# An FFN expert layer: second product, combine and output scatter by halves of 128 rows

## The chip, the cores and the metric

The kernel runs on one core of one Trainium2 chip. The metric is device microseconds of one execution, from the first to the last instruction on that core, as a median over several executions.

## What is computed

```python
x = x + gnn(layernorm(x), adj)             # x: 4096 x 256, adj: 4096 x 4096
x = x + ffn(layernorm(x))

# ffn: 8 experts, the best 2 per token; F = 1024, D = 256
logits = flat @ router_w + router_b
top_vals, top_idx = top_k(softmax(logits), 2)        # weights scaled to sum 1 -> comb
hidden = relu(einsum('td,edf->etf', flat, w1) + b1)
eout   = einsum('etf,efd->etd', hidden, w2) + b2
out    = einsum('te,etd->td', comb, eout)
```

The first part (the product with the adjacency matrix) fills the chip until about 560 us. The change touches only the second part, the experts, and what starts and ends it.

## The kernel before

Each token goes to two experts, so there are 8192 rows to work on. They are sorted by expert into a table in HBM (`xs`), padded so that each expert's rows make whole **tiles** of 256 rows, two halves of 128. There are 32 tiles or more (`FULL_TILES`) and at most 39 (`EXPERT_TILES`); how many are used depends on the routing, is counted on the chip (`tiles_used`) and read into a register. With the given inputs it is 36, tiles 0 to 35. Tiles 0 to 7 are written out, 8 to 31 run in loops of four, and 32 to 38 stand each in a branch that asks whether the tile is used (`has(s)`, line 324).

For a tile `s` the work goes like this:

- SyncE (`take`) loads its rows, transposed, into `x_t`. It waits first for `scattered`, so that an older tile's list of row numbers (`meta`) is no longer needed.
- TensorE, `first_product` (line 515): 48 matmuls into `h_ps`, four PSUM banks. ScalarE applies the ReLU and writes the high part of `h_hl` (lines 571 and 580), VectorE the low part (`split_hidden`, line 614, two instructions).
- TensorE, `second_product` (line 534): 48 matmuls into `y_ps`, 24 for each half of 128 rows. The order on TensorE is second product of tile `s - 2`, first product of tile `s`, second product of `s - 1`, and so on. Where tiles have run out, the last two second products stand back to back.
- VectorE, `combine` (lines 625 and 630): one `scalar_tensor_tensor` over both halves reads `y_ps`, scales it and adds the bias `b2_all`; then one `tensor_scalar` per half multiplies by the gate. It stands in the order of VectorE behind `split_hidden` of the next tile.
- GpSimd, `scatter` (line 662): one indirect DMA per half adds the rows to `out` in HBM. Before a tile's scatter, GpSimd waits until every scatter of the tile before has landed (`scattered`), since two tiles can add to the same row.

`y_ps` is 2 x 2 x 256 fp32 values per partition, two PSUM banks. Before, the first index is the parity `u` of the tile: both halves of a tile share a bank, and the next tile has the other. The semaphores count tiles: `product2` rises once per second product, `y1_ready` once per `scalar_tensor_tensor`, `y_ready` once per tile. TensorE waits for `y1_ready >= s - 1`, which says that tile `s - 2`, the last one in the same bank, has been read.

At the start, the second product of tile 0 waits also for `x2_ready` (the last reader of the memory that `y_ps` takes over), and `combine` of tile 0 waits for the DMA of `b2_all`, which SyncE can send only when the first part has ended. VectorE has the routing tables between the first tiles (`dve_tables`), and SyncE the ends of the experts' regions to clear (`clear_end`, eight DMAs) between `take` of tiles 9 and 10.

At the end GpSimd waits for all scatters: once for the first 32 tiles, and then in seven more branches, one per tile from 32 to 38, each of which waits and counts up `pool_waited` if its tile is used. Then the program's closing drain (line 55) runs on each engine, and the engines meet.

Of the kernel before, what the change touches and what calls it, by code (L numbers as in the profile page):

```python
# [5 lines left out]
ALU = mybir.AluOpType  # L6
# [23 lines left out]
def is_static(v):  # L30
    return isinstance(v, int)
# [10 lines left out]
def gnn_moe_kernel(nc, x, adj, router_w, router_b, w1, b1, w2, b2, out):  # L42
# [12 lines left out]
    with ctx:  # L55
# [445 lines left out]
        def pe_experts(pe, after_first, after_second):  # L501
            pe.wait_ge(full_routed, 1)

            def first_product(s, r, experts_of):
                e = tile_e(pe, s, experts_of)
                pe.wait_ge(w_resident, e + 1)
                pe.wait_ge(x_landed[r], landed(s, r))
                for f in range(FC):
                    if f % 2 == 0:
                        wait(pe, relu_ready, (s - 1) * FC + f + 2)  # L510
                    o = h_ps[:, f, :]
                    n = 0
                    for wh, xh in ((0, 0), (0, 1), (1, 0)):
                        for c in range(DC):
                            m = nc.tensor.matmul(o, w_res[:, bass.ds(e, 1), 0, wh, c * F + f * P:c * F + (f + 1) * P  # L515
                                                          ].rearrange("p o f -> p (o f)"),
                                                 x_t[:, r, xh * DC + c, :], start=(n == 0), stop=(n == 3 * DC - 1))
                            n += 1
                    if f % 2 == 1:
                        m.then_inc(product1, 1)  # L520

            def second_product(s, u, experts_of):
                e = tile_e(pe, s, experts_of)
                if is_static(s) and s < 2:
                    pe.wait_ge(x2_ready, NT - 1 + s)
                if is_static(s) and s == 0:
                    pe.wait_ge(w_parted, 4 * E)
                pe.wait_ge(h_lo_ready, s * 2 + 2)
                wait(pe, y1_ready, s - 1)
                for half in range(2):  # L530
                    n = 0
                    for f in range(FC):
                        for hh, wh in ((0, 0), (1, 0), (0, 1)):
                            m = nc.tensor.matmul(y_ps[:, u, half, :], h_hl[u][:, hh, f, half * P:(half + 1) * P],  # L534
                                                 w_res[:, bass.ds(e, 1), 1, wh, f * D:(f + 1) * D].rearrange("p o d -> p (o d)"),
                                                 start=(n == 0), stop=(n == 3 * FC - 1))
                            n += 1
                m.then_inc(product2, 1)

            def step(s, r, has, experts_of):  # L540
                if not is_static(s) or s >= 2:
                    with has(s - 2):
                        second_product(s - 2, r % 2, experts_of)
                    if is_static(s):
                        after_second(s - 2)
                with has(s):
                    first_product(s, r, experts_of)

            has = experts_looped(pe, step, after_first)
            for s in (EXPERT_TILES - 2, EXPERT_TILES - 1):  # L550
                with has(s):
                    second_product(s, s % 2, tile_expert)

        def act_experts(act, after):
# [9 lines left out]
            def hidden(s, u, part, experts_of):  # L564
                e = tile_e(act, s, experts_of)
                for f in range(part * FC // 2, (part + 1) * FC // 2):
                    if f % 2 == 0:
                        act.wait_ge(product1, s * (FC // 2) + f // 2 + 1)
                    if f % (FC // 2) == 0:
                        wait(act, h_lo_ready, (s - 1) * 2 + f // (FC // 2) + 1)  # L570
                    nc.scalar.activation(h_f[:, f, :], h_ps[:, f, :], ACT.Relu, bias=b1s[:, bass.ds(e, 1), f],  # L571
                                         scale=ch[:, bass.ds(e, 1)]).then_inc(relu_ready, 1)
                    if f % (FC // 2) == FC // 2 - 1:
                        act.wait_ge(relu_ready, s * FC + f + 1)
                        if f < FC // 2:
                            wait(act, product2, s - 1)
                            if is_static(s) and s == 1:
                                act.wait_ge(w_parted, 4 * E)
                        fs = slice(f + 1 - FC // 2, f + 1)
                        nc.scalar.activation(h_hl[u][:, 0, fs, :], h_f[:, fs, :], ACT.Copy).then_inc(h_hi_ready, 1)  # L580
# [13 lines left out]
        def dve_experts(dve, after):  # L594
# [3 lines left out]
            def share(s, r, experts_of):  # L598
# [1 line left out]
                u = r % 2  # L600
                e = tile_e(dve, s, experts_of)
                dve.wait_ge(exp_ready, s + 1)
                wait(dve, y_ready, s - 1)
                V.tensor_scalar(gate_den[:, u, :], gap_exp[:, u, :], 1.0, None, ALU.add).then_inc(gate_steps, 1)
                V.tensor_tensor(gate_num[:, u, :].rearrange("p (h o) -> p h o", o=1), meta[:, r, :, :].bitcast(F32)[:, :, bass.ds(e + 1, 1)],
                                gap_exp[:, u, :].rearrange("p (h o) -> p h o", o=1), ALU.max).then_inc(gate_steps, 1)
# [9 lines left out]
            def combine(s, u, experts_of):  # L616

                e = tile_e(dve, s, experts_of)
                dve.wait_ge(product2, s + 1)
                if is_static(s) and s == 0:  # L620
                    dve.wait_ge(b2_loaded, 16)
                    for b in range(2):
                        dve.wait_ge(xhl_stored[b], 16 * (LATE // 2))
                wait(dve, scattered, (s - 1) * 32)
                V.scalar_tensor_tensor(y[u], y_ps[:, u, :, :], c2[:, bass.ds(e, 1)],
                                       spread(b2_all[:, bass.ds(e, 1), :], [P, 2, D]), ALU.mult, ALU.add).then_inc(y1_ready, 1)
                dve.wait_ge(y1_ready, s + 1)
                dve.wait_ge(gate_steps, s * 3 + 3)
                for half in range(2):
                    m = V.tensor_scalar(y[u][:, half, :], y[u][:, half, :], gate_den[:, u, half:half + 1], gate_num[:, u, half:half + 1],  # L630
                                        ALU.mult, ALU.mult)
                m.then_inc(y_ready, 1)

            def step(s, r, has, experts_of):
                if is_static(s) and s == 2:
# [15 lines left out]
        def pool_experts(pool, after):  # L651
# [4 lines left out]
            def scatter(s, r):  # L656
                u = r % 2
                wait_apart(pool, meta_landed[r], meta_came(s, r))
                wait_apart(pool, scattered, s * 32)
                wait_apart(pool, y_ready, s + 1)  # L660
                for half in range(2):
                    nc.gpsimd.indirect_dma_start(out[:, :], bass.IndirectOffsetOnAxis(ap=meta[:, r, half, 0:1], axis=0),  # L662
                                                 y[u][:, half, :], None, compute_op=ALU.add).then_inc(scattered, 16)

# [1 line left out]
                with has(s):  # L666
                    scatter(s, r)

            has = experts_looped(pool, step, after)
            pool.wait_ge(scattered, FULL_TILES * 32)  # L670
            for s in range(FULL_TILES, EXPERT_TILES):
                with has(s):
                    pool.wait_ge(scattered, (s + 1) * 32)
                    pool.sem_inc(pool_waited, 1)

        block = ctx.enter_context(nc.Block())

# [880 lines left out]
```

## Time and profile before

| | us |
|---|---|
| median of 3 runs | 956.41 |
| lowest, highest | 956.37, 957.28 |
| the profiled execution | 957.77 |
| its span, first to last instruction | 955.9 |
| TensorE busy in it | 892.1 |
| VectorE, ScalarE, GpSimd busy | 653.5, 626.7, 351.6 |

The mean granted clock is 0.986 of full speed. A row of a timeline gives an instruction's start and duration in us from the span's start, and in brackets how long its engine had been idle and what released it. A row of the chain of waits gives a step on the way back from the last instruction: its start, its length and what it is. "POOLq", "PEldq" and the like are the sequencers of the engines, which handle branches, loads of registers and semaphores.

### The profile page before, as it was taken

The page shows a single profiled execution, that of the slowest core. Times are in us where ns is not written, and L with a number is a line of the kernel's source. Part 1 is how long each engine was busy: PE and PEld are TensorE (multiplying, and loading weights), DVE is VectorE, ACT ScalarE, POOL GpSimd, SP SyncE. Part 2 cuts the span into 40 slices and gives each one's busy share as a digit, 9 for nine tenths or more (in the row PEclk, how much of TensorE's full clock was granted, in tenths as well). Part 3 has the DMA queues.
Part 4 walks back from the last instruction along what each step waited for, and adds up shares of the span by engine and source line. Part 5 has one row for each costly group of instructions (what it writes and reads, how often), then busy time and mean ns, then how long its engine had stood idle before and what let it go on. Part 6 is the DMA issues. An engine that isn't in the chain of part 4 may idle for free.

```text
span 955.9 us, 22646 instructions
## 1 busy us (share of the span) xinstructions
PE 892.1 (93%) x6795; PEld 793.9 (83%) x6796; DVE 653.5 (68%) x1369; ACT 626.7 (66%) x1120; POOL 351.6 (37%) x261
## 2 busy tenths in 40 slices
PE   0689999999999999999998999999999999999993
PEld 0579988988888888889887878888888888888883
DVE  5867879899899998998998765554444444444441
ACT  5677777777777777778775566565556655655660
POOL 4401233344533533435334362563223322322332
PEclk9989999999999999999998999999999999999997
DMA  6965766686667666865763779546333433333352
GB/s 238 243 250 214 266 222 220 225 302 239 219 250 272 251 221 231 291 248 207 262 227 131 236 193 321 152 84 148 49 51 52 55 47 56 49 51 50 52 77 29
DMA packets 114207, 166.90 MB, mean 175 GB/s; under 512 B 62752, under 2 KB 102240, under 8 KB 106336
## 3 DMA queue, kind: packets, MB, share of 16 engines
q1 hardware_dynamic: 91568, 139.81, 43.9%
q0 software_dynamic: 13440, 18.36, 11.5%
q10 hardware_dynamic: 9136, 7.91, 2.5%
q8 instruction: 36, 0.59, 0.2%
q14 instruction: 27, 0.22, 0.1%
HBM read 112.13 MB, written 43.70 MB: 163 GB/s over the span
## 4 chain that ended last, share of the span: by engine, by line
PE 69%; DVE 10%; ACT 8%; issue 8%; DMA 2%; SPq 1%; ACTq 1%; POOL 0%; DVEq 0%; POOLq 0%
PE h_ps L515 18%; PE y_ps L534 17%; PE acc_ps L1444 17%; PE acc_ps L1449 9%; PE tr_ps L1429 7%; DVE adj_tiles L1140 3%; ACT inc_hi L936 3%; ACT mask L924 3%; DVE inc_lo L1155 2%; DVE second L1272 1%; PE lg_ps L1473 1%; DVE stats L1108 1%; ACT w_junk L984 1%; PE ep_ps L1464 1%; DMA x_t<-expert_rows 1%
## 5 line engine op out<-in xcount | busy, mean ns | idle before, releaser
L1444 PE MATMUL acc_ps<-cur,inc_hi 128*128 128x512 f32 x1024 | 374.9, 403 | 5.0 <-DVE inc_lo L1155 5.0
L1449 PE MATMUL acc_ps<-cur,inc_lo 128*128 128x256 f32 x1024 | 294.1, 292 | 15.9 <-DVE inc_lo L1155 15.8
L571 ACT ACTIVATE h_f<-h_ps,b_scaled,relu_scale 128x256 f32<-128x256 f32 x288 | 141.9, 559 | 141.6 <-PE h_ps L515 140.6
L1444 PEld LDWEIGHTS acc_ps<-cur,inc_hi 128*128 128x128 f32 x1024 | 196.7, 192 | 45.5 <-DVE inc_lo L1155 6.7
L1449 PEld LDWEIGHTS acc_ps<-cur,inc_lo 128*128 128x128 f32 x1024 | 197.6, 193 | 19.9 <-DVE inc_lo L1155 18.4
L1140 DVE SCALAR_TENSOR_TENSOR adj_tiles<-mask,rinv,adj_tiles 128x1024 f32<-128x1024 uint8 x128 | 203.5, 1590 | 0.0
L515 PE MATMUL h_ps<-x_t,w_resident 128*128 128x256 f16 x1728 | 194.6, 273 | 1.0 <-DMA x_t<-expert_rows 1.0
L1155 DVE TENSOR_TENSOR inc_lo<-tr_ps,inc_hi 128x1024 fp32r<-128x1024 f32 x128 | 155.8, 1217 | 56.7 <-ACT inc_hi L936 56.5
L534 PE MATMUL y_ps<-w_resident,h_hl 128*128 x1728 | 194.4, 273 | 0.0
L515 PEld LDWEIGHTS h_ps<-x_t,w_resident 128*128 x1728 | 168.5, 98 | 21.3 <-issue 1.4
L534 PEld LDWEIGHTS y_ps<-w_resident,h_hl 128*128 128x128 f16 x1728 | 168.7, 98 | 19.9
L614 DVE TENSOR_TENSOR h_hl<-h_f,h_hl 128x1024 f16<-128x1024 f32 x72 | 88.3, 1226 | 138.5 <-ACT h_hl L580 138.5
L936 ACT ACTIVATE inc_hi<-tr_ps 128x1024 fp32r<-128x1024 f32 x128 | 130.1, 1017 | 41.5 <-PE tr_ps L1429 41.5
L1429 PE MATMUL tr_ps<-ident,adj_tiles 128*128 128x128 f32 x1024 | 136.6, 278 | 15.9 <-DVE adj_tiles L1140 15.9
L924 ACT ACTIVATE mask<-adj_tiles,mask_bias 128x1024 uint8<-128x1024 f32 x128 | 145.9, 1140 | 0.0
L1429 PEld LDWEIGHTS tr_ps<-ident,adj_tiles 128*128 128x128 f32 x1024 | 121.3, 143 | 29.0 <-DVE adj_tiles L1140 18.9
L830 POOL TENSOR_TENSOR tok<-tok 128x256 f32<-128x256 f32 x32 | 30.4, 950 | 218.0 <-ACT tok L943 218.0
L662 POOL DMA_INDIRECT out_dram<-y_odd,meta x36 | 56.5, 1569 | 125.2 <-DVE y_odd L630 96.0
L662 POOL DMA_INDIRECT out_dram<-xhl,meta x36 | 57.8, 1605 | 119.5 <-DVE xhl L630 108.7
L847 POOL DMA_INDIRECT expert_rows<-rows,slot_i x56 | 75.3, 1345 | 15.7 <-issue 15.5
L580 ACT ACTIVATE h_hl<-h_f 128x1024 f16<-128x1024 f32 x72 | 76.1, 1057 | 2.3
L823 POOL TENSOR_TENSOR w_parts<-w_in,w_parts 128x1024 f16<-128x1024 f32 x28 | 69.0, 2476 | 10.0 <-ACT w_parts L1002 9.8
(159 smaller groups left out, 596.6 us busy)
## 6 DMA issues: line engine op xcount, KB each, us to landing
adj_tiles<-in_adj_dram SPq DMA_DIRECT2D x32, 2048.0 KB, 8.2
w_in<-in_L_ffn_w_dram SPq DMA_DIRECT2D x16, 1024.0 KB, 10.7
split_weights<-w_parts SPq DMA_DIRECT2D x14, 1024.0 KB, 8.0
w_resident<-split_weights SPq DMA_DIRECT2D x7, 2048.0 KB, 10.8
x_in<-in_x_dram SPq DMA_DIRECT2D x8, 512.0 KB, 4.9
tok<-in_x_dram SPq DMA_DIRECT2D x32, 128.0 KB, 7.9
out_dram<-tok ACTq DMA_DIRECT2D x32, 128.0 KB, 1.8
rows<-token_inputs SPq DMA_DIRECT2D x7, 514.0 KB, 8.1
```

Source lines behind the costliest of these rows:

```text
L515: m = nc.tensor.matmul(o, w_res[:, bass.ds(e, 1), 0, wh, c * F + f * P:c * F + (f + 1) * P].rearrange("p o f -> p (o f)"), x_t[:, r, xh * ...
L534: m = nc.tensor.matmul(y_ps[:, u, half, :], h_hl[u][:, hh, f, half * P:(half + 1) * P], w_res[:, bass.ds(e, 1), 1, wh, f * D:(f + 1) * D]. ...
L571: nc.scalar.activation(h_f[:, f, :], h_ps[:, f, :], ACT.Relu, bias=b1s[:, bass.ds(e, 1), f], scale=ch[:, bass.ds(e, 1)]).then_inc(relu_rea ...
L614: V.tensor_tensor(h_hl[u][:, 1, fs, :], h_f[:, fs, :], h_hl[u][:, 0, fs, :], ALU.subtract).then_inc(h_lo_ready, 1)
L662: nc.gpsimd.indirect_dma_start(out[:, :], bass.IndirectOffsetOnAxis(ap=meta[:, r, half, 0:1], axis=0), y[u][:, half, :], None, compute_op= ...
L924: nc.scalar.activation(mask[:, u % 2, cols], adj_t[:, u % 4, cols], ACT.Sign, bias=mask_bias[:, 0:1], scale=MASK_SCALE, accum_out=cnt4[:, ...
L936: nc.scalar.activation(inc_hi[:, g % 2, :], tr_ps[:, g % 2, :], ACT.Copy).then_inc(hi_ready, 1)
L1140: nc.vector.scalar_tensor_tensor(a, mask[:, u % 2, g * GW:(g + 1) * GW], rinv[:, u % 2:u % 2 + 1], a, ALU.mult, ALU.add, accum_out=deg4[:, ...
L1155: nc.vector.tensor_tensor(inc_lo[:, g % 2, :], tr_ps[:, g % 2, :], inc_hi[:, g % 2, :].bitcast(F32), ALU.subtract).then_inc(lo_ready, 1)
L1429: m = nc.tensor.transpose(tr_ps[:, g % 2, j * P:(j + 1) * P], adj_t[:, u % 4, (g * GJ + j) * P:(g * GJ + j + 1) * P], ident[:])
L1444: return nc.tensor.matmul(acc, inc_hi[:, g % 2, j * P:(j + 1) * P], cur[:, jc, :, :].rearrange("p h d -> p (h d)"), start=(jc == 0), stop= ...
L1449: return nc.tensor.matmul(acc[:, 0:D], inc_lo[:, g % 2, j * P:(j + 1) * P], cur[:, jc, 0, :], start=False, stop=False)
```

## The change

The halves become the unit. `y_ps` gets the half as its first index, so each half has its own PSUM bank, and the two parities of tiles share it. The last matmul of each half raises `product2`; `combine` handles a half as soon as `product2` says so, with a `scalar_tensor_tensor` of 128x256 and then its `tensor_scalar`; `y1_ready` and `y_ready` rise once per half; and GpSimd waits for each half's `y_ready` ahead of that half's DMA. Since a bank now also holds the tile before, TensorE waits ahead of each half for `y1_ready` of the same half of tile `s - 1`, in place of tile `s - 2`. At tile 0 both banks are written at once, so it waits for `x2_ready >= NT` there, and tile 1 no longer does. At the end GpSimd reads the used count into a register and waits once for 32 times that count; the seven branches are gone.

```diff
             def second_product(s, u, experts_of):
-                if is_static(s) and s < 2:
-                    pe.wait_ge(x2_ready, NT - 1 + s)
+                if is_static(s) and s == 0:
+                    pe.wait_ge(x2_ready, NT)
...
                 pe.wait_ge(h_lo_ready, s * 2 + 2)
-                wait(pe, y1_ready, s - 1)
                 for half in range(2):
+                    wait(pe, y1_ready, (s - 1) * 2 + half + 1)
...
-                            m = nc.tensor.matmul(y_ps[:, u, half, :], h_hl[u][:, hh, f, half * P:(half + 1) * P],
+                            m = nc.tensor.matmul(y_ps[:, half, u, :], h_hl[u][:, hh, f, half * P:(half + 1) * P],
...
-                m.then_inc(product2, 1)
+                    m.then_inc(product2, 1)
...
             def combine(s, u, experts_of):
-                dve.wait_ge(product2, s + 1)
...
                 wait(dve, scattered, (s - 1) * 32)
-                V.scalar_tensor_tensor(y[u], y_ps[:, u, :, :], c2[:, bass.ds(e, 1)],
-                                       spread(b2_all[:, bass.ds(e, 1), :], [P, 2, D]), ALU.mult, ALU.add).then_inc(y1_ready, 1)
-                dve.wait_ge(y1_ready, s + 1)
                 dve.wait_ge(gate_steps, s * 3 + 3)
                 for half in range(2):
-                    m = V.tensor_scalar(y[u][:, half, :], y[u][:, half, :], gate_den[:, u, half:half + 1], gate_num[:, u, half:half + 1],
-                                        ALU.mult, ALU.mult)
-                m.then_inc(y_ready, 1)
+                    dve.wait_ge(product2, s * 2 + half + 1)
+                    V.scalar_tensor_tensor(y[u][:, half, :], y_ps[:, half, u, :], c2[:, bass.ds(e, 1)],
+                                           b2_all[:, bass.ds(e, 1), :].rearrange("p o d -> p (o d)"), ALU.mult, ALU.add).then_inc(y1_ready, 1)
+                    dve.wait_ge(y1_ready, s * 2 + half + 1)
+                    V.tensor_scalar(y[u][:, half, :], y[u][:, half, :], gate_den[:, u, half:half + 1], gate_num[:, u, half:half + 1],
+                                    ALU.mult, ALU.mult).then_inc(y_ready, 1)
...
             def scatter(s, r):
                 wait_apart(pool, scattered, s * 32)
-                wait_apart(pool, y_ready, s + 1)
                 for half in range(2):
+                    wait_apart(pool, y_ready, s * 2 + half + 1)
...
-            has = experts_looped(pool, step, after)
-            pool.wait_ge(scattered, FULL_TILES * 32)
-            for s in range(FULL_TILES, EXPERT_TILES):
-                with has(s):
-                    pool.wait_ge(scattered, (s + 1) * 32)
-                    pool.sem_inc(pool_waited, 1)
+            experts_looped(pool, step, after)
+            used = pool.value_load(tiles_used[0:1, 0:1], min_val=FULL_TILES, max_val=EXPERT_TILES)
+            wait_apart(pool, scattered, used * 32)
```

Two other waits (ScalarE's and VectorE's on `product2` and `y_ready`) only count in halves now and wait for the same event. After the change the scatter stands at line 661 and the `scalar_tensor_tensor` at line 627.

The first place is the end of GpSimd's program. Before, behind the last tile's two DMAs (`meta_landed2` belongs to tile 38), stand a wait and a jump per tile; the pair of the last two rows is there seven times in all:

```order
L662 DMA out_dram<-xhl,meta 4352x256 [waits meta_landed2,scattered,y_ready]
L662 DMA out_dram<-xhl,meta 4352x256
L666 UNCONDITIONAL_BRANCH
L324 COMPARE_AND_BRANCH [waits scattered]
L672 UNCONDITIONAL_BRANCH [waits scattered]
```

After, each DMA waits for its own half, and the used count is loaded ahead of a single wait:

```order
L661 DMA out_dram<-xhl,meta 4352x256 [waits meta_landed2,scattered,y_ready]
L661 DMA out_dram<-xhl,meta 4352x256 [waits y_ready]
L665 UNCONDITIONAL_BRANCH
L669 TENSOR_LOAD tiles_used
L669 ISA x2
L774 REGISTER_ALU
L55 UNCONDITIONAL_BRANCH [waits scattered]
```

What moved there: seven branches went, a register load came, and the wait for the last landing has only the closing jump behind it.

The second place is VectorE's `combine` of one of the last tiles. Before, one instruction of 512 columns waits for the whole second product:

```order
L489 ISA x2
L625 ISA [waits scattered,product2]
L625 SCALAR_TENSOR_TENSOR y_odd<-y_ps,out_scale,b_all 128x512
L630 TENSOR_SCALAR y_odd<-y_odd,gate_den,gate_num 128x256 [waits gate_steps,y1_ready]
L630 TENSOR_SCALAR y_odd<-y_odd,gate_den,gate_num 128x256
L648 UNCONDITIONAL_BRANCH
```

After, there are two pairs, and the second one has its own wait:

```order
L489 ISA x2
L627 ISA [waits product2,gate_steps,scattered]
L627 SCALAR_TENSOR_TENSOR y_odd<-y_ps,out_scale,b_all 128x256
L630 TENSOR_SCALAR y_odd<-y_odd,gate_den,gate_num 128x256 [waits y1_ready]
L627 SCALAR_TENSOR_TENSOR y_odd<-y_ps,out_scale,b_all 128x256 [waits product2]
L630 TENSOR_SCALAR y_odd<-y_odd,gate_den,gate_num 128x256 [waits y1_ready]
L647 UNCONDITIONAL_BRANCH
```

So the first half's two instructions now stand ahead of the wait for the second half's product.

The third place is TensorE at the second product of tile 1, behind the last router product. Before:

```order
L1473 MATMUL lg_ps<-rw,xnT 128x8
L489 TENSOR_LOAD full_expert
L489 ISA x2
L534 ISA [waits h_lo_ready,x2_ready]
L534 MATMUL y_ps<-w_resident,h_hl 128x256 x2
```

After:

```order
L1469 MATMUL lg_ps<-rw,xnT 128x8
L489 TENSOR_LOAD full_expert
L489 ISA x2
L534 ISA [waits y1_ready,h_lo_ready]
L534 MATMUL y_ps<-w_resident,h_hl 128x256 x2
```

Tile 1 had no wait for VectorE's reading before; now it waits for the first half of `combine` of tile 0. In this product and all later ones the 25th matmul, the first of the second half, also carries a wait for `y1_ready`; in the loops one register operation at most has come in ahead of it.

## Rows read from the trace of the kernel before

**Rows 1.** The page, its first part: busy us, share, instructions.

```profile
PE 892.1 (93%) x6795; PEld 793.9 (83%) x6796; DVE 653.5 (68%) x1369; ACT 626.7 (66%) x1120; POOL 351.6 (37%) x261
```

**Rows 2.** TensorE's waits, 575 us to the end: us in total, times, longest.

```profile
PE h_ps L515 <- DMA x_t<-expert_rows: 1.0, 1, 1.0
```

**Rows 3.** The chain that ended last, from 900 us: start, us, what.

```profile
930.27 5.25 PE y_ps L534 x48
...
939.87 3.73 DMA out_dram<-xhl,meta
...
943.74 0.75 issue
```

**Rows 4.** The timeline from 925 us to the end.

```profile
932.84 1.23 DVE L614 TENSOR_TENSOR h_hl<-h_f,h_hl 128x1024 f16<-128x1024 f32 x1 [1.68 <-ACT h_hl L580]
935.69 0.75 DVE L625 SCALAR_TENSOR_TENSOR xhl<-y_ps,out_scale,b_all 128x512 f32<-128x512 f32 x1 [1.63 <-PE y_ps L534]
936.48 0.74 DVE L630 TENSOR_SCALAR xhl<-xhl,gate_den,gate_num 128x256 f32<-128x256 f32 x2
938.01 1.55 POOL L662 DMA_INDIRECT out_dram<-xhl,meta  x1 [7.07 <-DVE xhl L630]
...
944.48 1.55 POOL L662 DMA_INDIRECT out_dram<-y_odd,meta  x1 [3.06 <-DMA out_dram<-xhl,meta]
946.34 1.55 POOL L662 DMA_INDIRECT out_dram<-y_odd,meta  x1 [0.30 <-issue]
```

**Rows 5.** Lines 674, 324, 55 from 944 us: duration ns min/median/max, first and last start.

```profile
L674 POOLq EVENT_SEMAPHORE  x4: 17/17/17, 945.3 to 950.2; - x4
...
L324 POOLq COMPARE_BRANCH  x10: 34/45/53, 944.7 to 950.6; - x10
...
L55 POOLq EVENT_SEMAPHORE  x2: 17/17/17, 955.7 to 955.8; - x2
...
L55 POOLq DRAIN  x1: 4968/4968/4968, 950.7 to 950.7; - x1
```

**Rows 6.** Lines 1164, 625, 630 and 323, whole span, same columns.

```profile
L1164 DVE SCALAR_TENSOR_TENSOR tok<-acc_ps,rdeg,tok x32: 466/475/484, 63.9 to 562.4; 128x256 f32<-128x256 f32 x32
...
L625 DVE SCALAR_TENSOR_TENSOR y_odd<-y_ps,out_scale,b_all x18: 749/751/752, 590.1 to 940.9; 128x512 f32<-128x512 f32 x18
...
L630 DVE TENSOR_SCALAR y_odd<-y_odd,gate_den,gate_num x36: 404/410/414, 590.9 to 942.0; 128x256 f32<-128x256 f32 x36
...
L323 POOLq TENSOR_LOAD <-tiles_used x1: 514/514/514, 906.9 to 906.9; - x1
```

**Rows 7.** The timeline of the experts' start, 575 to 642 us.

```profile
582.96 0.75 DVE L625 SCALAR_TENSOR_TENSOR xhl<-y_ps,out_scale,b_all 128x512 f32<-128x512 f32 x1 [1.97 <-DMA b_all<-in_L_ffn_b_dram]
582.99 5.40 PE L534 MATMUL y_ps<-w_resident,h_hl 128*128 x48
...
632.83 0.75 DVE L625 SCALAR_TENSOR_TENSOR y_odd<-y_ps,out_scale,b_all 128x512 f32<-128x512 f32 x1 [0.44 <-issue]
...
635.17 1.61 POOL L662 DMA_INDIRECT out_dram<-y_odd,meta  x1 [2.76 <-DVE y_odd L630]
```

**Rows 8.** The chain that ended last, 640 to 720 us.

```profile
637.09 3.77 DMA out_dram<-y_odd,meta
...
657.52 4.89 DMA x_t<-expert_rows
...
662.84 5.43 PE h_ps L515 x48
```

**Rows 9.** The timeline again, GpSimd and VectorE at once near 600 us.

```profile
599.01 1.60 POOL L662 DMA_INDIRECT out_dram<-y_odd,meta  x1 [9.43 <-DMA out_dram<-xhl,meta]
...
600.12 0.73 DVE L630 TENSOR_SCALAR xhl<-xhl,gate_den,gate_num 128x256 f32<-128x256 f32 x2
```

**Rows 10.** TensorE at a second product in a loop: sequencer, then engine.

```profile
L534 PEldq FUSED_REGOPS  x16: 46/46/60, 740.6 to 742.7; - x16
...
741.47 3.77 PE L534 MATMUL y_ps<-w_resident,h_hl 128*128 x33
```

More of the change, by code:

```diff
@@ L575, in hidden @@
                         if f < FC // 2:
-                            wait(act, product2, s - 1)
+                            wait(act, product2, (s - 1) * 2)
                             if is_static(s) and s == 1:
@@ L602, in share @@
                 dve.wait_ge(exp_ready, s + 1)
-                wait(dve, y_ready, s - 1)
+                wait(dve, y_ready, (s - 1) * 2)
                 V.tensor_scalar(gate_den[:, u, :], gap_exp[:, u, :], 1.0, None, ALU.add).then_inc(gate_steps, 1)
```

## The prediction

> **What bounds the kernel now.** I read the page's engine shares first, then TensorE's waits in the stage that the change touches, then the chain of waits at the end. TensorE is busy 93% of the span [rows 1]. From 575 us on it waits for anything just once, 1.0 us, for the input rows of tile 10 [rows 2]; otherwise first and second products follow each other without a gap, 5.24 us each. So in the stage of the experts nothing that VectorE or GpSimd do faster can shorten the time while TensorE runs. There remain two places. One is the **tail**: TensorE's chain gives way at about 940.8 us, and the span ends at 955.9 us. The last 15 us are combine, scatter, landing and closing. The other is the single wait near 662 us, which hangs on a scatter through SyncE.
>
> **The tail as it is.** The second product of tile 34 ends at 930.27 + 5.25 = 935.52 [rows 3]. Combine starts at 935.69, 0.17 later, and ends at 936.48 + 0.74 = 937.22; GpSimd starts the first scatter at 938.01, 0.79 later [rows 4]. The second starts at 939.87 and lands 3.73 us after that, at 943.60 [rows 3]. Tile 35 is ready at about 942.5, but its scatter must wait for that landing, which is the wait that ends last; it starts at 944.48, 0.88 after the landing, and its second half at 946.34, 1.86 after the first [rows 4]. That one has landed when line 674 runs for the last time, at 950.2; branches follow until 950.6, and a drain of 4.97 us from 950.7 closes the program [rows 5].
>
> **The tail after, step by step.** (1) The first half of tile 34 is complete on TensorE at 930.27 + 2.62 = 932.89. VectorE is still in split_hidden of tile 35 until 932.84 + 1.23 = 934.07 [rows 4], so combine of this half starts there. (2) Its price: the trace has a scalar_tensor_tensor of 128x256 out of PSUM, 0.475 us, and the tensor_scalar at 0.41 us [rows 6]; with 0.04 between the two that is 0.93 us, so the half is ready at 935.00. (3) GpSimd starts 0.79 later, at 935.79, and can start the second half at 935.79 + 1.86 = 937.65. The second half is ready at 935.69 + 0.93 = 936.62, and 0.79 later is 937.41, so GpSimd's own pace decides: 937.65. (4) It lands at 937.65 + 3.73 = 941.38, in place of 943.60, so 2.22 us earlier. (5) Tile 35's halves are ready at 938.14 + 0.17 + 0.93 = 939.24 and at 941.86, the first ahead of that landing and the second ahead of GpSimd's next turn, so the landing still decides, and everything behind it moves by **2.22 us**. As long as a scatter must wait for the scatter before it, this is all the earlier start can give.
>
> (6) The seven branches: only those behind the last landing lie on the path. Between 950.2 and 950.7 there are three, some 0.165 us each (950.24, 950.41, 950.57 by the span of the rows) [rows 5]. After, one jump is left, which I price as one branch: a gain of 0.33, between nothing, if the drain ends when it does for a reason of its own, and 0.5. The new load of the count takes 0.51 us [rows 6] and some 0.3 of register work; it runs on GpSimd's sequencer between the last DMA's issue and its landing 3.8 us later, and costs nothing while that landing is later than the load. Tail in all: **2.55 us**, between 1.3 (a GpSimd that is held up, below, and no gain from branches) and 2.8.
>
> **What the change adds.** *Steady state, tiles 8 to 33.* VectorE does 2 x 0.475 in place of 0.751 us [rows 6], 0.2 more per tile, and idles 1.6 to 1.7 us ahead of each combine [rows 4]; behind the waiting second half stand share and split_hidden of the next tile, which wait for ScalarE longer than that. So: nothing. TensorE has a new wait ahead of its second half. It asks for a reading of the tile before that ended a whole first product (5.24 us) earlier. The trace doesn't show a wait inside a second product; the nearest row is the register work at its entry, 16 pieces from 740.6 on, when the first matmul starts only at 741.47 [rows 10]: the sequencer is 0.9 us ahead, and one more piece of 0.05 us doesn't use that up. I take 0, between 0 and 0.05 per tile, 1.3 us in all for 26 tiles.
>
> *Back-to-back products of tiles 34 and 35.* TensorE's second product of 35 waits for the first half of 34 to be read: 934.07 + 0.475 = 934.55, against a start at 935.52. Nothing. The second half is read by 936.2 and is wanted at 938.1.
>
> *The start.* The second product of tile 1 starts at 582.99, and combine of tile 0 at 582.96, since the bias came late [rows 7]. Now the product waits for that combine's first half: 582.96 + 0.475 = 583.44, plus a restart of TensorE. The row for a restart is the wait for tile 10: rows landed at 657.52 + 4.89 = 662.41, matmul at 662.84, 0.43 [rows 8]; the lower end is 0.1, one register step. So TensorE, and all behind it, moves by **0.55 to 0.88 us later**. This doesn't reach the end as it is, since TensorE waits 1.0 us near 662 anyway [rows 2]. What decides there is the landing of tile 10's rows, and that hangs on the scatter of tile 5, whose second half starts at 637.09 and lands 3.77 later [rows 8]; SyncE then needs until 662.41 for its other errands. Combine of tile 5 stands at 632.83, its scatter at 635.17 [rows 7]. With everything 0.55 to 0.88 later: combine at 633.38 to 633.71, first half ready 0.93 later, scatter 0.82 after that (as before: 635.17, with the tile ready at 632.83 + 0.79 + 0.73 = 634.35) at 635.13 to 635.46, second half 1.92 later (637.09 less 635.17) at 637.05 to 637.38. That is 0.04 earlier to 0.29 later than before. TensorE's wait shrinks, and tile 10 starts about **0.1 us later** (between 0.6 earlier, were the new wait free, and 0.5 later).
>
> Sum: 2.55 - 0.1 = **2.45 us**. The profiled execution was 957.77 us (span 955.9), so it should become 955.3; the same off the median of the runs, 956.41, gives **953.95 us**.
>
> **The rivals.**
>
> *GpSimd and VectorE get into each other's way* (one of the two waits for the other). In the new tail the second half's tensor_scalar, 936.2 to 936.6, falls into the descriptor work of the first half's scatter, 935.79 to 937.34; before, VectorE was idle there. If VectorE had to wait until GpSimd is done, the second half would be ready at 937.34 + 0.41 = 937.75, its scatter would start at 938.54 in place of 937.65, and 0.9 of the 2.22 would be gone: 954.85 us. Against it: near 600 us two such tensor_scalars start at 600.12, in the middle of a scatter from 599.01 to 600.61, and take 0.73 as elsewhere; the scatter takes 1.60 in place of 1.55 [rows 9]. The Trainium skill's page "SBUF — State Buffer", section "Who interferes with whom", says that tensor_scalar can run in a mode that takes the port which VectorE shares with GpSimd, and that whoever issues first blocks the other for the whole instruction. By that rule the time would be this rival's; the row speaks against it, and I keep 1 in 10.
>
> *The start is paid in full.* If the scatter of tile 5 moves by more than the 1.0 us wait can hide, or the bias comes later, the loss passes through one to one: 0.55 to 0.9 us, 954.6 to 954.9. Chance 0.12.
>
> *The end doesn't move*: the drain or the meeting of the engines waits for something other than the last landing, so that an earlier landing only lengthens the drain. Its 4.97 us, from 950.7 to 955.7 [rows 5], are not explained by any row, which speaks for it; that it starts as soon as the last branch is done speaks against it. Time: 956.4, no change. Chance 0.08.
>
> *Slower: a hole in the second product.* If the new wait in its middle made TensorE's sequencer fall back so far that the array runs dry, each of 36 tiles would pay. It takes 2.45 + 1.9 = 4.35 us to end slower by over 0.2%, so 0.12 us per tile, all of the 0.9 us lead of rows 10 and a bit. Time then 958.3 or more. For it: TensorE is the bound with no gap in which to hide it. Against it: the wait has been fulfilled 5 us earlier, and the order has one register operation more at most. Chance 0.06.
>
> *The scatters don't really split* (GpSimd still starts the first half only when both are ready): then only the quicker second half counts, 937.22 - 936.62 = 0.6 us. The order shows a wait per DMA, so I give that no chance of its own.
>
> **How the numbers follow.** 0.2% of the time, 1.9 us, is about what a measurement of this kernel can tell from no change; faster by more means under 954.5. The forecast has 0.64, all of it faster. The GpSimd rival, 0.10, is within 0.2%; the paid start, 0.12, straddles the bound, a third of it faster; the unmoved end, 0.08, within; the hole, 0.06, slower. That makes 0.68 faster, 0.26 within, 0.06 slower. The range goes from 953.0 (the wait at 662 us shrinks and the branches give all) to 956.0 (GpSimd held up and 1.3 us of small holes), and leaves out the unmoved end, the hole and a little below.
>
> **What would show it.** In the profile after: TensorE's wait for tile 10 under 0.6 us and a new one of 0.55 to 0.9 us near 583, released by VectorE; no other wait of TensorE from 575 us on, and 5.24 us per product still; two scalar_tensor_tensor of some 0.475 us per tile; at the end, the scatter of tile 35 some 2.3 us earlier behind TensorE's last product, and one branch between the last landing and the drain, itself still 4.97. A drain that is longer, a tensor_scalar of over 1 us in the tail, or gaps in second products would make it wrong.

## The result, and the profile after

| | us |
|---|---|
| predicted, with range | 953.95 (953.0 to 956.0) |
| the changed kernel, median of 7 runs | 953.46 (951.2 to 954.1) |
| the kernel before, beside it, median of 7 runs | 956.91 (956.36 to 957.71) |
| ratio, with 95% interval | 0.9959 (0.9948 to 0.997) |
| the profiled execution | 952.75, span 951.0 |

The ratio times the 956.41 us from which the prediction started is 952.5 us: the sign and the size are as forecast, but the time lies below the range, and the gain is 3.9 us where 2.45 was worked out. Where does the rest come from? Three stretches of the two profiles answer. I cut each span at the first product of tile 0 and at the last second product; these times are worked out from the matmul records of each trace.

| profile | tile 0 begins | last second product begins | end | from tile 0 to the last product | behind it |
|---|---|---|---|---|---|
| before | 560.86 | 935.34 | 955.93 | 374.49 | 20.58 |
| after | 558.05 | 932.82 | 951.00 | 374.76 | 18.18 |

The tail gave 2.40 us, the stage of the experts cost 0.27. Sum 2.13 us: that is the prediction's part. The other 2.81 us lie ahead of tile 0, where the diff changes nothing.

**The tail.** The timeline of the changed kernel from 931 us on (start, duration, engine, line, operation; in brackets the idle time before it and what ended it); combine and the scatters answer to [rows 4]:

```profile
931.96 0.41 DVE L630 TENSOR_SCALAR xhl<-xhl,gate_den,gate_num 128x256 f32<-128x256 f32 x1
933.02 0.48 DVE L627 SCALAR_TENSOR_TENSOR xhl<-y_ps,out_scale,b_all 128x256 f32<-128x256 f32 x1 [0.64 <-PE y_ps L534]
933.17 1.55 POOL L661 DMA_INDIRECT out_dram<-xhl,meta  x1 [7.07 <-DVE xhl L630]
933.54 0.41 DVE L630 TENSOR_SCALAR xhl<-xhl,gate_den,gate_num 128x256 f32<-128x256 f32 x1
935.07 1.55 POOL L661 DMA_INDIRECT out_dram<-xhl,meta  x1 [0.35 <-issue]
...
939.79 1.55 POOL L661 DMA_INDIRECT out_dram<-y_odd,meta  x1 [3.16 <-DVE y_odd L630]
941.64 1.55 POOL L661 DMA_INDIRECT out_dram<-y_odd,meta  x1 [0.30 <-issue]
```

The first scatter of tile 34 starts at 933.17, 0.36 us behind the start of the last second product; before it was 938.01 - 935.34 = 2.67. It starts 0.8 us after its tensor_scalar, as worked out, and goes while TensorE is still at work. The tensor_scalar at 933.54 lies wholly inside it and takes 0.41 us. The row at 939.79 names VectorE as what released the scatter of tile 35, but VectorE's first half of that tile was ready at 936.81. What ended last was the landing of tile 34 at 938.90, 0.89 us ahead of the start, and the chain of waits (start, length, what) still goes through it, as in [rows 3]:

```profile
931.45 0.49 DVE xhl L627
...
931.96 0.42 DVE xhl L630
...
933.17 0.83 POOL out_dram L661
...
935.07 3.83 DMA out_dram<-xhl,meta
...
941.64 1.55 POOL out_dram L661
```

The end, as in [rows 5] (line 775 is the wait for the used count, line 55 the closing; duration ns min/median/max, then first and last start):

```profile
L775 POOLq EVENT_SEMAPHORE  x1: 17/17/17, 945.7 to 945.7; - x1
```

```profile
L55 POOLq DRAIN  x1: 4968/4968/4968, 945.8 to 945.8; - x1
```

The last row lands at 945.69, and the drain starts at 945.80: 0.11 us, where 0.59 stood before (950.14 to 950.72). The drain is 4.968 us long as before, to the nanosecond.

**The start.** TensorE's waits from 572 us to the end, which answer to [rows 2] (us in total, times, longest):

```profile
PE h_ps L515 <- DMA x_t<-expert_rows: 0.5, 1, 0.5
PE y_ps L534 <- DVE xhl L627: 0.4, 1, 0.4
```

The wait of 1.0 us has become 0.5, and the new one is there. The timeline around it, answering to [rows 7]:

```profile
580.03 0.48 DVE L627 SCALAR_TENSOR_TENSOR xhl<-y_ps,out_scale,b_all 128x256 f32<-128x256 f32 x1 [1.85 <-DMA b_all<-in_L_ffn_b_dram]
...
580.77 3.45 PE L534 MATMUL y_ps<-w_resident,h_hl 128*128 x30 [0.44 <-DVE xhl L627]
...
632.37 1.61 POOL L661 DMA_INDIRECT out_dram<-y_odd,meta  x1 [3.46 <-DVE y_odd L630]
```

TensorE starts 0.26 us after the combine's first half (580.51 to 580.77). By the first product's clock this second product begins 0.58 us later than before (22.72 in place of 22.14 us after tile 0's start). The scatter of tile 5 starts at 632.37 - 558.05 = 74.32, where it was 635.17 - 560.86 = 74.31. Tile 10's first product, at 660.13 in the timeline and 662.84 in [rows 8], begins 102.08 us after tile 0's, against 101.98: 0.10 later.

**Steady state.** All products from tile 11 to the end of the loop follow each other in 5.24 us, as before. The two scalar_tensor_tensor of a tile take 0.48 each:

```profile
L627 DVE SCALAR_TENSOR_TENSOR xhl<-y_ps,out_scale,b_all x36: 466/483/485, 580.0 to 933.0; 128x256 f32<-128x256 f32 x36
```

**Ahead of tile 0.** The busy time by windows (window, length, then busy us and instructions of TensorE, its weight loads, VectorE, ScalarE, GpSimd; PEclk, DMA share, GB/s). The kernel before:

```profile
50.00:54.00 4.00, 2.12 (x9) 1.53 (x8) 1.98 (x5) 3.77 (x7) 0.00 (x0) 0.88 0.89 365
54.00:58.00 4.00, 3.14 (x14) 2.98 (x15) 2.09 (x5) 2.56 (x5) 0.00 (x0) 0.57 1.07 436
...
518.00:522.00 4.00, 2.33 (x8) 2.04 (x9) 3.97 (x11) 0.00 (x0) 0.15 (x1) 0.58 0.81 246
522.00:526.00 4.00, 4.00 (x19) 3.44 (x18) 2.14 (x4) 0.80 (x2) 0.25 (x1) 0.57 1.01 352
```

The changed kernel:

```profile
50.00:54.00 4.00, 2.85 (x9) 1.96 (x7) 2.12 (x5) 3.77 (x7) 0.00 (x0) 0.59 0.86 352
54.00:58.00 4.00, 3.28 (x22) 3.00 (x23) 2.96 (x5) 2.43 (x5) 0.00 (x0) 1.00 1.03 422
...
518.00:522.00 4.00, 3.98 (x16) 3.47 (x16) 3.97 (x9) 0.00 (x0) 0.00 (x0) 0.63 0.99 294
522.00:526.00 4.00, 4.00 (x28) 3.53 (x27) 1.51 (x4) 2.82 (x5) 1.41 (x2) 1.00 1.08 424
```

In both, TensorE runs at the lower of its levels (1.2 GHz, a granted clock of 0.5; the upper one, 2.4 GHz, is 1.00) for some stretches near 50 and near 520 us, each time after it had been partly idle; a PEclk of 0.57 is the mean of both levels in that window. In the changed kernel's profile these stretches come to an end earlier: from 54 us it does 22 matmuls in 4 us where the kernel before does 14, from 522 us 28 where it does 19. By the starts of the same matmuls in both traces the changed kernel is 0.14 us ahead before the first of these places and 1.5 behind it, gains 1.3 more at the second, and is 2.81 ahead at tile 0. Whether the change brought that about, or chance, the two profiles can't tell.

### The profile page after: what moved, and what is told of

The parts are those of the page before. It is cut to its first block, busy times and chain, and to the rows that moved or that the text cites. A ratio compares the mean times of both kernels' runs of the same rounds, so it can differ in the third digit from the quotient of the medians.

```text
span 951.0 us, 22761 instructions
## 1 busy us (share of the span) xinstructions
PE 890.2 (94%) x6795; PEld 792.3 (83%) x6796; DVE 662.7 (70%) x1405; ACT 626.8 (66%) x1120; POOL 350.7 (37%) x261
## 4 chain that ended last, share of the span: by engine, by line
PE 66%; DVE 10%; ACT 8%; issue 8%; SPq 3%; DMA 2%; ACTq 1%; POOL 0%; DVEq 0%; POOLq 0%
PE acc_ps L1440 17%; PE y_ps L534 16%; PE h_ps L515 16%; PE acc_ps L1445 9%; PE tr_ps L1425 7%; DVE adj_tiles L1136 3%; ACT inc_hi L932 3%; ACT mask L920 3%; DVE inc_lo L1151 2%; SPq L346 2%; DVE second L1268 1%; PE lg_ps L1469 1%; DVE stats L1104 1%; ACT w_junk L980 1%; DMA b_all<-in_L_ffn_b_dram 1%
```

## The experiments

Theory A: the change gives what was worked out, some 2.2 to 2.45 us behind the start of tile 0, and the place of the half-clock stretches is a matter of the single execution. Theory B: the changed program makes the first part quicker too, although no instruction of that part was changed. Each kernel below ran beside the kernel before.

**The kernel before, once more** (no edit).

> The kernel before, unchanged, against itself. The profile after the change shows 951.0 us against 955.9: 2.8 us of it lie ahead of the first expert tile (first product at 558.05 in place of 560.86), where no instruction changed; 2.4 lie behind the last second product. Theory A (stretches at half clock fall by chance on busy or idle stretches of TensorE in the first part): the two copies differ by under 0.1%, but single executions of the same kernel spread by 1 to 3 us, and the first product of tile 0 starts anywhere from 558 to 561 us. Theory B (the changed program itself makes the first part faster): this kernel starts its first expert tile at 560.5 to 561.5 us again, and its times stay within 956.3 to 957.8.

Measured: 956.42 us (954.55 to 958.33, 12 runs), ratio 0.9994 (0.9984 to 1.0003); tile 0 begins at 561.34, from there to the end 395.23 us (395.07 in the first profile). So the part from tile 0 on is steady to 0.2 us, while the runs of one kernel spread over 3.8.

**The changed kernel, three times more** (no edit), in three comparisons.

> The changed kernel once more, beside the copy of before on the same chip. Theory A: the stretch from the first product of tile 0 to the end of the span is 393.0 us as in the first profile (before 395.1), so 2.1 us shorter; the first part differs from profile to profile without a sign, and the ratio comes out at 0.9975 (2.0 to 2.6 us). Theory B: the first part is again 1 us or more shorter, and the ratio is 0.996 or less.

> The changed kernel, unaltered, on the chip and beside the runs on which the other three stand, as their measure. Theory 1 (the change gives 2.2 to 2.5 us behind the first tile and nothing ahead of it): ratio to the kernel before 0.9972 to 0.9980; from the first product of tile 0 to the end 392.8 to 393.1 us, whenever the first product of tile 0 begins. Theory 2 (the 3.5 us of the first comparison are the change's own): ratio 0.996 or below and tile 0 beginning 2.5 us or more ahead of the kernel before's 560.9 to 561.3 us.

> The changed kernel, unaltered, beside the two runs ahead. Theory 1 (the change gives 2.2 to 2.5 us): ratio 0.9972 to 0.9980 to the kernel before; from first product to end 392.8 to 393.2 us. Theory 2 (3.5 us as in the first comparison): 0.9965 or below.

| | median, runs | ratio (95%) | tile 0 begins | tile 0 to end |
|---|---|---|---|---|
| first comparison | 953.46, 7 | 0.9959 (0.9948 to 0.997) | 558.05 | 392.95 |
| second | 954.43, 12 | 0.9977 (0.9967 to 0.9987) | 561.35 | 392.86 |
| third | 953.91, 9 | 0.9972 (0.9962 to 0.9982) | 559.52 | 393.18 |
| fourth | 954.8, 12 | 0.9974 (0.9963 to 0.9985) | 560.53 | 392.08 |

Theory A holds: the same kernel begins tile 0 anywhere from 558.05 to 561.35, and from there to the end it needs 392.1 to 393.2 us, 2.4 less than before on average (392.77 against 395.15, the mean of the two profiles). The windows of the second profile look like those of the kernel before, 13 matmuls from 54 us on:

```profile
54.00:58.00 4.00, 3.05 (x13) 2.86 (x14) 2.14 (x5) 2.66 (x5) 0.00 (x0) 0.63 1.02 420
```

From 54 us on the third profile has 22 matmuls, like the first, and the fourth 14, like the second. All 33 runs of the last three comparisons have a mean of 954.31, the 79 of the kernel before beside them 956.76: 2.46 us, and twice its standard error of 0.22 puts it between 2.0 and 2.9. Since 2.4 of that lie behind the start of tile 0, what the change gives or takes ahead of it is at most some 0.5 us. The first comparison was the odd one: its interval (0.9948 to 0.997) doesn't reach the three later ratios. Why all its runs of the changed kernel were that quick isn't shown; the one profile among them has 2.81 us of it ahead of tile 0.

**The wait at the end alone** (the seven branches out, everything else as before).

```diff
-            pool.wait_ge(scattered, FULL_TILES * 32)
-            for s in range(FULL_TILES, EXPERT_TILES):
-                with has(s):
-                    pool.wait_ge(scattered, (s + 1) * 32)
-                    pool.sem_inc(pool_waited, 1)
+            used = pool.value_load(tiles_used[0:1, 0:1], min_val=FULL_TILES, max_val=EXPERT_TILES)
+            wait_apart(pool, scattered, used * 32)
```

> Before, with the end of GpSimd's program alone changed: the count is loaded and one wait takes the place of the seven branches; products, combine and scatter as before. By the prediction's step 6 the time from the last landing to the drain falls from 0.59 us to 0.1 to 0.27, the drain stays 4.97: 0.3 to 0.5 us in all. Rival (the drain ends when it likes): the drain grows by as much, 0. Theory B, if it is the end's code that counts: over 1 us gained in the first part; theory A: no shift with a sign there.

**The halves alone** (the seven branches kept: the same edit, taken back from the changed kernel).

> The change without its end: halves in products, combine and scatter, and the seven branches kept. Prediction: the scatter of tile 35 starts some 2.2 us earlier behind TensorE's last product, 0.6 us are paid at the second product of tile 1 and found again in the wait for tile 10; 1.7 to 2.0 us gained behind the first part. Theory A: nothing more. Theory B, if it is the halves' code: the first part is over 1 us shorter, 3 us or more in all.

Measured: the wait alone 956.23 us, ratio 0.999 (0.998 to 1.0); the halves alone 954.59, ratio 0.9976 (0.9968 to 0.9985). From the last landing to the drain the first takes 0.11 us, the second 0.59. So the branches are worth 0.48 us, and what the ratio of the first shows beyond that is within its interval; nearly all the rest is the halves'.

**GpSimd waits for the whole tile** (the changed kernel; only the early start of the scatter is taken away).

```diff
+                wait_apart(pool, y_ready, s * 2 + 2)
                 for half in range(2):
-                    wait_apart(pool, y_ready, s * 2 + half + 1)
                     nc.gpsimd.indirect_dma_start(out[:, :], ...
```

> The changed kernel, but GpSimd waits for both halves of a tile before it issues the first of the tile's two scatters; products, VectorE's order, banks and the single wait at the end stay. Theory 1 (the gain of the tail is the scatter of half 0 starting under the second half's product and combine): half 0 of the last tile can no longer go ahead of half 1, so the start of the scatter of tile 34 goes back by about the length of half a product and its combine, 1.9 us, less what the smaller combine behind the last half saves against one over the whole tile. From the start of the last second product to the end it should be 19.6 to 20.2 us (18.2 and 17.9 in the two profiles of the changed kernel, 20.6 and 20.9 before), the time 955.9 to 956.5. Theory 2 (the gain comes from the banks or from the shorter combine on VectorE, and the scatters follow whatever releases them): 18.0 to 18.8 us, the time within 0.5 us of the changed kernel.

Measured: 956.84 us, ratio 0.9996 (0.9985 to 1.0008), beside the changed kernel's 0.9972. From the last second product on it takes 19.96 us. GpSimd in that stretch:

```profile
937.88 1.55 POOL L661 DMA_INDIRECT out_dram<-xhl,meta  x1 [7.07 <-DVE xhl L630]
939.73 1.63 POOL L661 DMA_INDIRECT out_dram<-xhl,meta  x1 [0.30 <-issue]
945.10 1.55 POOL L661 DMA_INDIRECT out_dram<-y_odd,meta  x1 [3.73 <-DMA out_dram<-xhl,meta]
```

The first scatter starts 1.94 us behind the start of the last second product (935.94), not 0.36, and the next tile waits 3.73 us for the landing. Banks, products and combine are those of the changed kernel, and nothing of the gain is left that a timing can tell. From tile 0 to the end this profile takes 394.76 us, 0.4 less than before, about what the branches are worth. Theory 1 holds: nearly all of the gain is the first half's early scatter.

**The bias ahead** (the changed kernel; SyncE loads `b2_all` ahead of the rows of tiles 4 to 7).

```diff
-            for s in range(4, XS):
-                take(sp, s, s, full_row)
             sp.wait_ge(w_stored, 16 * 2 * (E - 1))
             sp.dma_start(b2_all[:].rearrange("p e d -> p (e d)"), ...
+            for s in range(4, XS):
+                take(sp, s, s, full_row)
```

> The changed kernel, with SyncE's load of the second bias moved ahead of its loads of the rows of tiles 4 to 7. Theory 1 (TensorE's new wait for the combine of tile 0, 0.4 to 1.3 us at the second product of tile 1, comes from a combine that is itself released late by that load): the wait is gone, no period between first products above 5.4 us there; the wait for the rows of tile 10 stays, and takes back part. From the first product of tile 0 to the end 392.2 to 392.8 us (392.95 and 392.86 in the two profiles of the changed kernel), the time 0 to 0.6 us below the changed kernel's. Theory 2 (the start is bound by the rows of tile 10 and later, whatever the wait for the combine is): from first product to end 392.8 to 393.1 us, the time the same as the changed kernel's.

> The changed kernel with the load of the second bias moved ahead, once more, beside the changed kernel. In the first pair the profiles put it 1.4 to 1.7 us ahead from the first product to the end, but the medians were alike (953.87 and 953.91 us). Theory 1 (the gain is there in every execution, and the alike medians of 6 and 9 runs are the first part's spread): from first product to end 391.3 to 391.7 us, the time 1.0 to 1.7 us below the changed kernel's. Theory 2 (the move costs the stage ahead of the first tile what it saves behind it): the first product of tile 0 begins 1 us or more later than in the changed kernel's profiles on average, and the medians are again alike.

**Six clearing writes ahead of the rows of tile 9 as well.**

```diff
-            for s in range(XS, XS + 2):
-                take(sp, s, late_slot(s), full_row)
+            take(sp, XS, late_slot(XS), full_row)
             sp.wait_ge(bases_ready, 1)
-            for e in range(E):
+            for e in range(6):
+                clear_end(sp, e)
+            take(sp, XS + 1, late_slot(XS + 1), full_row)
+            for e in range(6, E):
                 clear_end(sp, e)
```

> As the run before, and six of SyncE's clearing writes are put between its loads of the rows of tiles 8 and 9, so that the load of tile 10 isn't queued behind all of them at once. Theory 1 (the two waits of TensorE near the start are all that the start has to give): both are gone, every period between products from tile 2 on is 5.24 to 5.3 us up to the entry to the tiles outside the loop; from the first product of tile 0 to the end 391.8 to 392.4 us, the time 0.6 to 1.2 us below the changed kernel's and about 3 us below the kernel before. Theory 2 (another transfer takes the place of the one moved): a wait for the rows of tile 9 or 11 of 0.5 us or more, and the time within 0.4 us of the changed kernel's.

Measured, bias ahead: 953.87 (ratio 0.9967, 0.9955 to 0.998) and 952.96 (0.9961, 0.9947 to 0.9975); with the clears 954.04 (0.9971, 0.996 to 0.9982). From tile 0 to the end 391.47, 391.49 and 391.44 us: 1.3 less than the changed kernel, more than expected, and the clears add nothing to it. TensorE waits for nothing at all from 572 us on: the wait for tile 10's rows is gone with the other one, since tile 10 begins 100.86 us after tile 0 in all three. Its cause stands in the timeline of the first:

```profile
582.05 0.48 DVE L627 SCALAR_TENSOR_TENSOR xhl<-y_ps,out_scale,b_all 128x256 f32<-128x256 f32 x1 [0.83 <-DVE gate_den L608]
```

```profile
634.82 1.61 POOL L661 DMA_INDIRECT out_dram<-y_odd,meta  x1 [3.48 <-DVE y_odd L630]
```

Combine of tile 0 isn't released by the bias any more, and the scatter of tile 5 starts 73.74 us after tile 0 (561.08) in place of 74.32. That is 0.6 us; its last landing comes 1.1 us earlier (79.46 and 80.58 after tile 0), since in the first profile of the changed kernel the landing itself took 0.5 us longer. The medians show less of it: of the first pair they were alike with the changed kernel's beside it (953.87 and 953.91), of the second 1.8 us ahead. All 12 runs against the 21 of the changed kernel beside them: means 953.35 and 954.24, 0.9 us with a standard error of 0.37. Theory 2 of the second run, that the first part pays for it, has tile 0 at 561.08 and 559.55, which is within the spread of every kernel here, and so isn't borne out.

This version, with a mean of 953.35 against 956.80 beside it, is faster than the kernel before. That it is faster than the changed kernel too is shown from tile 0 on alone: of the three timings, the one with the clears included, two show no difference that stands clear of the spread (0.3 and 0.0 us between the means).

**The bias ahead in the kernel before.**

> The kernel before, with nothing but SyncE's load of the second bias moved ahead of its loads of the rows of tiles 4 to 7. It tells whether the 1.5 us that this move took off the changed kernel's start in its profile belong to the move alone. Theory 1 (the load held up the combine of tile 0, so the scatters behind it and with them the rows of tile 10, in both kernels): the wait for the rows of tile 10, 1.0 us in the kernel before, is gone; from the first product of tile 0 to the end 394.0 to 394.4 us (395.07 and 395.23 before), the time 0.7 to 1.2 us below the kernel before. Theory 2 (the move helps only where TensorE waits for the combine by halves): 394.9 to 395.3 us, the time as before.

Measured: 957.02 us, ratio 0.9997 (0.9988 to 1.0006), 395.01 us from tile 0 to the end. Theory 1 misses. Combine of tile 0 does come 1.2 us earlier by tile 0's clock, but the scatter of tile 5 starts at 635.79 - 561.48 = 74.31, the same as before to 0.01, and the wait stays:

```profile
PE h_ps L515 <- DMA x_t<-expert_rows: 0.9, 1, 0.9
```

What stands ahead of combine of tile 5 is VectorE's work on the routing tables, whose last instruction is the first of these two rows:

```profile
632.60 0.42 DVE L486 TENSOR_SCALAR tile_row<-row_f 1x39 int32<-1x39 f32 x1
633.46 0.75 DVE L625 SCALAR_TENSOR_TENSOR y_odd<-y_ps,out_scale,b_all 128x512 f32<-128x512 f32 x1 [0.44 <-issue]
```

So there the scatter of tile 5 hangs on VectorE's own order, not on the bias; the second product of tile 5 had ended 2.4 us ahead of that combine. The halves give that scatter some 0.6 us, and the changed kernel loses just these to its own new wait 50 us earlier: moving the bias gets them back, and without the halves there is nothing to get.

## Why the prediction was right, and where it was wrong

*The tail*, 2.55 us: right. Measured 2.40 in the first pair, and the mean over four profiles of the changed kernel (18.18, 17.93, 18.03, 17.76) is 17.98 against 20.76 before: 2.78. By the start of the last second product the four scatters were forecast at 0.45, 2.31, 6.92 and 8.77 us and came at 0.36, 2.26, 6.97 and 8.83. The landing of tile 34 still decides, GpSimd's pace is 1.90 and 1.85.

*The branches*, 0.33 of it: mis-sized. 0.48 went: of the 0.59 us between the last landing and the drain 0.11 is left, less than the 0.165 priced for the one jump that stays, and three branches had been counted at 0.5. That is near the upper bound given.

*The start*, 0.1 us later: right in the first pair, step by step: 0.58 later at the second product of tile 1, the scatter of tile 5 unmoved, tile 10 0.10 later. In the other three profiles the first step cost 0.77 to 1.58 us (the wait for the bias is longer there), and tile 10 began 101.64 to 102.46 after tile 0, against 101.57 and 101.99 before: on average 0.3 later, still a fraction of what was lost at the first step, because the wait behind it takes it up. So *the start is paid in full* did not come to pass, but in the profile with 1.58 the wait for tile 10 was used up and 0.5 to 0.9 us got through.

*Steady state at nothing*: right inside the loop, 5.24 us each, so *the hole* fell. Outside it one hole of some 0.2 us came that no step had: see the last section.

*GpSimd and VectorE in each other's way*: the tensor_scalar that was in doubt lies inside the first scatter of tile 34 and takes 0.41 us, and that scatter 1.55. The Trainium skill's page "SBUF — State Buffer", section "Who interferes with whom", says that when VectorE is in a mode that takes both ports, whichever of it and GpSimd issues first blocks the other for the whole instruction. Nothing of that is seen at this place; whether this tensor_scalar ran in such a mode no run shows. Between 597 and 620 us three tensor_scalars of 72 do take 0.58 to 0.71 beside work of GpSimd, two of them ending while that still runs, and none lies on the path.

*The end doesn't move*: refuted by the drain's 4.968 us in every profile.

*The scatters don't split*, 0.6 us: that is the kernel in which GpSimd waits for the whole tile. With the branches gone as well, its tail was 0.6 to 1.0 us shorter than before, and the time the same.

**The step that failed** is "How the numbers follow": the range ended at 953.0 because it took in the unknowns of the experts' stage alone ("the wait at 662 us shrinks and the branches give all"), and put any difference in the first 560 us at nothing without a reason; the three runs at hand agreed within 0.9 us. In the first pair of profiles that term measured 2.81 us. The first part isn't constant. Tile 0 begins between 558.05 and 561.35 in profiles of one kernel, and single runs of the kernel before lie between 953.97 and 958.8. Two medians of seven runs each can then be off by a microsecond, and the first comparison was off by more than that: 0.9959 where the next three gave 0.9972 to 0.9977. A range with a microsecond more at either end for the first part would have held the first result too. 0.9974 of 956.41 is 953.9 us, the predicted time, but that is in part luck: by the means of the profiles the tail gave 2.78 us in place of 2.55 and the stage of the experts lost 0.40 in place of 0.1, and the two misses cancel.

## What to carry to other kernels

Where the last output waits for the one before, start the first part of it as early as its data allow: here the early scatter of a half gave all but 0.5 us of the gain, and smaller banks or combines without it gave nothing that a timing can tell. A wait that a change adds near the start can be paid out of a later wait, but look at what holds it: one load moved in a queue took both away. And before a range is drawn for a gain of 0.3%, find out by how much untouched stretches differ between executions of one kernel; comparing times from a common event behind them (here tile 0) tells the change from the spread with two profiles.

## What the runs showed that was not expected

The clock of the untouched part: TensorE's stretches at a granted clock of 0.5 fall differently from execution to execution, near 50 and near 520 us where it is partly idle. In the first pair of profiles they make up nearly all of the 2.81 us; in profiles of one kernel the start of the experts differs by up to 3.3 us.

A hole at the way out of the loop: in every profile in which the first half's scatter goes early, one period near 880 us is 5.40 to 5.45 us in place of 5.24. TensorE's sequencer loads two registers ahead of that second product, one of them in 0.50 us:

```profile
L489 PEldq TENSOR_LOAD <-tile_expert x1: 504/504/504, 884.6 to 884.6; - x1
```

In the kernel before the same load took 0.30 us, and so it did where GpSimd waits for the whole tile:

```profile
L489 PEldq TENSOR_LOAD <-tile_expert x1: 301/301/301, 887.9 to 887.9; - x1
```

Neither of these two has the hole. What makes the load longer wasn't tried and stays open; the 0.2 us more fit the size of the hole, so that at this entry, with its two loads, the sequencer's lead (0.9 us in [rows 10]) seems to be used up.
